# The last three stages of an eight-stage residual block as one program of ten slots

## What was changed

The three loops become one unrolled program of ten slots. In slot s, batch s is in stage 4 ("A"), batch s-1 in stage 5 ("M") and batch s-2 in stage 6 ("C"); slots 0, 1, 8 and 9 have fewer than three batches. Each engine goes through the three in a fixed order. Batch b is stored when its stage 6 is done. ScalarE normalises (with scale and bias per row), squares, and applies weight and bias of the group norm; GpSimd keeps the statistics only; VectorE multiplies by the group deviation. The gate work takes four tiles at once. The bias of stages 4 and 6 is a matmul of three bfloat16 rows with ones. Projections of 392 columns become one of 136 and one of 256. Some buffers are doubled or tripled.

```diff
+        def el_tensor(t):
...
+            turn_x("A", 0)
+            project_a("A", 0)
+            for sl in range(SLOTS):
+                a, mx, c = stages(sl)
+                if a is not None:
+                    base("A", a)
+                if c is not None:
+                    turn_x("C", c)
+                if a is not None:
+                    turn_gated("A", a)
+                if c is not None:
+                    project_a("C", c)
+                if a is not None:
+                    lora("A", a)
+                if sl + 1 < B:
+                    turn_x("A", sl + 1)
+                if c is not None:
+                    base("C", c)
+                if mx is not None:
+                    turn_mixed(mx)
+                if a is not None:
+                    turn_x("M", a)
+                if c is not None:
+                    turn_gated("C", c)
+                if sl + 1 < B:
+                    project_a("A", sl + 1)
+                if c is not None:
+                    lora("C", c)
+                if a is not None:
+                    project_mix(a)
+        def el_scalar(a):
+            def normal(kind, b):
...
+                for j in range(TILES):
+                    i = n % 3 * TILES + j
+                    ins = a.activation(lxn[n % 2][:, j, :], X[:, b * TILES + j, :], ACT.Identity,
+                                       bias=lnb[:, i:i + 1], scale=lrs[:, i:i + 1])
...
+            def squares(b):
+                need(a, s["cen"], b + 1)
+                a.activation(sq[:, :, :], hh[:, :, :], ACT.Square).then_inc(s["sq"], 1)
...
+            for sl in range(SLOTS):
+                la, mx, lc = stages(sl)
+                if lc is not None:
+                    turned("C", lc)
+                if la is not None:
+                    gates("A", la)
+                if mx is not None:
+                    tanh(mx)
+                if la is not None:
+                    gated("A", la)
+                if mx is not None:
+                    squares(mx)
+                if sl + 1 < B:
+                    normal("A", sl + 1)
+                    turned("A", sl + 1)
+                if la is not None:
+                    normal("M", la)
+                if mx is not None:
+                    root(mx)
+                if lc is not None:
+                    gates("C", lc)
+                if mx is not None:
+                    for k in range(KT):
+                        weighed(mx, k)
+                if la is not None:
+                    turned("M", la)
+                if lc is not None:
+                    gated("C", lc)
+                if mx is not None:
+                    normal("C", mx)
+        def el_vector(v):
...
+            def scale(b):
+                need(v, s["sd"], b + 1)
...
+                v.tensor_tensor(groups, groups, rs8[:, :].unsqueeze(2).to_broadcast(wide), ALU.mult).then_inc(s["gn"], 1)
...
+            for sl in range(SLOTS):
+                la, mx, lc = stages(sl)
+                if la is not None:
+                    gates1("A", la)
+                if mx is not None:
+                    before_tanh(mx)
+                if la is not None:
+                    gates2("A", la)
+                if mx is not None:
+                    centre(mx)
+                if sl + 1 < B:
+                    spread("A", sl + 1)
+                if la is not None:
+                    add("A", la)
+                    spread("M", la)
+                if mx is not None:
+                    variance(mx)
+                if lc is not None:
+                    gates1("C", lc)
+                if mx is not None:
+                    scale(mx)
+                if lc is not None:
+                    gates2("C", lc)
+                if mx is not None:
+                    add_mixed(mx)
+                    spread("C", mx)
+                if lc is not None:
+                    add("C", lc)
+        def el_sync(sp):
+            o = out.rearrange("b (h p o) e -> b p h (o e)", h=2, o=2)
+            for b in range(B):
+                need(sp, el["added"], UNIT["C", b] + 1)
+                sp.dma_start(o[b], X[:, b * TILES:(b + 1) * TILES, :].rearrange("p (h o) e -> p h (o e)", o=2)).then_inc(s_out, 16)
```

More of the change, by code:

```diff
@@ L143, in part @@
             return ap
-        bank = [ctx.enter_context(nc.psum_tensor(f"bank{i}", [P, 512], F32))[:, :] for i in range(8)]
+        banks = ctx.enter_context(nc.psum_tensor("bank", [P, 8 * 512], F32))[:, :]
+        bank = [banks[:, i * 512:(i + 1) * 512] for i in range(8)]
         s_w = {n: sem(f"s_{n}") for n in ("const", "late", "shared", "expert", "zrow", "turns")}
@@ L174, in build @@
         maxrow, written, stacked = ([sem(f"at_{n}{i}") for i in range(2)] for n in ("maxrow", "written", "stacked"))
-        lo = sems("lo", PREP + " biased read up lg chain ex gated tr gT lora")
-        mi = sems("mx", PREP + " prev biased pre chain th ve sd rs8 gn tr x")
+        el = sems("el", "stats aggr veps rstd xn xt xnT xa lg ex chain gated tr gT lora added bias "
+                  "proj pre th cen sq ve sd gn hT ev mixed")
         block = ctx.enter_context(nc.Block())
@@ L189, in stand @@
             eng.sem_inc(s_stood, 1)
[L191 to L229, removed]
@@ L1590, in lora_scalar @@
[L1590 to L1616, removed]
@@ L1694, in build @@
-        used[0] = 0
+        llg = part([P, TILES, LE])
+        ltop = part([P, TILES, 8])
+        lidx = part([P, TILES, 8], U32)
+        lidxf = part([P, TILES, 8])
+        ldiff = part([P, TILES, 1])
+        lex = part([P, TILES, 1])
+        lden = part([P, TILES, 1])
+        lgw = part([P, TILES, LK])
+        loh = part([P, TILES, LK, LE])
+        lgm = part([P, TILES, LE])
+        gxa = part([P, TILES, LR])
+        gT = part([LR, TILES * P])
         mr = part([P, TILES, RD])
@@ L1703, in build @@
         rs8 = part([P, TILES * G])
-        def mix_tensor(t):
-            s = mi
-            def project(b):
-                ln_tensor(t, s, b)
-                need(t, s["xnT"], (b + 1) * KT)
-                need(t, s["pre"], b)
+        newton = part([P, TILES * G])
+        lxn = [xn, part([P, TILES, E])]
+        lxnT = [xnT, part([P, KT, T]), part([P, KT, T])]
+        lmv = part([P, 3 * TILES, 2])
+        lrs = part([P, 3 * TILES])
+        lnm = part([P, TILES])
+        lnb = part([P, 3 * TILES])
@@ new lines, in build @@
+        bl_c = part([P, E], BF16)
+        bl_r = part([P, E])
+        bl_w = blh[:, 0:E // 2].bitcast(BF16)
+        AW = LR + LE
+        xa_ps = banks[:, 2 * 512:4 * 512].rearrange("p (h c) -> p h c", c=512)[:, :, 0:2 * AW].rearrange("p h (j c) -> p h j c", c=AW)
+        out_ps = banks[:, 4 * 512:6 * 512].rearrange("p (j e) -> p j e", e=E)
+        mix_ps = banks[:, 6 * 512:8 * 512].rearrange("p (j e) -> p j e", e=E)
+        SLOTS = B + 2
+        LN_AT, UNIT = {("A", 0): 0}, {}
+        for sl in range(SLOTS):
+            for kind, b in (("A", sl + 1), ("M", sl), ("C", sl - 1)):
+                if 0 <= b < B and (kind, b) not in LN_AT:
+                    LN_AT[kind, b] = len(LN_AT)
+            for kind, b in (("A", sl), ("C", sl - 2)):
+                if 0 <= b < B:
+                    UNIT[kind, b] = len(UNIT)
@@ new lines, in stages, with turn_x, project_a @@
+        def stages(sl):
+            return [b if 0 <= b < B else None for b in (sl, sl - 1, sl - 2)]
+        def el_tensor(t):
+            s = el
+            turned, gated = [0], [0]
+            def turn_x(kind, b):
+                n = LN_AT[kind, b]
+                need(t, s["xn"], n + 1)
+                need(t, s["xnT"], n * KT)
+                need(t, s["gT"], gated[0])
+                for k in range(KT):
+                    for j in range(TILES):
+                        m = t.transpose(bank[k][:, j * P:(j + 1) * P], lxn[n % 2][:, j, k * P:(k + 1) * P], ident[:, :])
+                    m.then_inc(s["xt"], 1)
+                turned[0] = n + 1
+            def project_a(kind, b):
+                n, u = LN_AT[kind, b], UNIT[kind, b]
+                need(t, s["xnT"], (n + 1) * KT)
+                need(t, s["gated"], u)
@@ new lines, in base @@
+            def base(kind, b):
+                n, u = LN_AT[kind, b], UNIT[kind, b]
+                need(t, s["added"], u)
+                need(t, s["bias"], 1)
+                for j in range(TILES):
+                    for k in range(KT):
+                        t.matmul(out_ps[:, j, :], lxnT[n % 3][:, k, j * P:(j + 1) * P], wl[:, k, 0:E],
+                                 start=(k == 0 and j % 2 == 0), stop=False, skip_group_check=True)
+                    t.matmul(out_ps[:, j, :], ones[0:3, :], bl_w[0:3, :], start=False, stop=False, skip_group_check=True)
@@ new lines, in turn_gated, with lora @@
+            def turn_gated(kind, b):
+                u = UNIT[kind, b]
+                need(t, s["gated"], u + 1)
+                need(t, s["xnT"], turned[0] * KT)
+                need(t, s["gT"], u)
```

(138 more changed lines are left out.)

343 lines of the change are left out of this document (98 added, 245 removed).

## What the kernel has to compute

```python
def _L1_ffn_ref(x, W, b, lora_A, lora_B, gate_w, gate_b):        # stages 4 and 6
    base = x_flat @ W.T + b
    logits = x_flat @ gate_w.T + gate_b
    topk_logits, topk_idx = jax.lax.top_k(logits, 2)             # 2 of 8
    gates = jax.nn.softmax(topk_logits, axis=-1)
    xA = jnp.einsum('nd,erd->ner', x_flat, lora_A)               # 8 adapters of rank 16
    delta_all = jnp.einsum('ner,eor->neo', xA, lora_B)
    ...
    return base + sum of the 2 chosen deltas * gates

def _L1_attn_ref(X, S_n, W_Q, hh_b, gn_weight, gn_bias):          # stage 5
    Q = jax.nn.relu(rope_rotate(X @ W_Q))                        # first 64 features turned
    H = jnp.tanh(Q + hh_b)
    out = group_norm_rows(H)                                     # 32 groups of 8
    out = jnp.swapaxes(out, -2, -1).reshape(B, T, C)
    return out
...
x = x + 0.5 * _L1_ffn_ref(_layernorm(x), ...)
x = x + _L1_attn_ref(_layernorm(x), ...)
x = x + 0.5 * _L1_ffn_ref(_layernorm(x), ...)
```

## Where the time went without the edit

| what | before |
|---|---|
| median of 3 runs | 2360.24 us (2359.19 to 2364.02) |
| the profiled execution, its time and its span | 2361.93 us, 2360.1 us |
| TensorE matmul (PE), busy share of the span | 86% |
| VectorE (DVE) | 55% |
| ScalarE (ACT) | 36% |
| GpSimd (POOL) | 33% |
| granted TensorE clock, mean | 0.936 |
| last VectorE work of the third stage | 1931.2 us |

### Its profile

How to read it: one execution, slowest core, us unless ns; L and a number is a source line. 1 busy time by engine, 2 the same in 40 slices (tenths; PEclk the granted TensorE clock), 3 DMA queues, 4 the chain that set the end, 5 groups by cost and what they waited for, 6 DMA issues and landing times.

```text
span 2360.1 us, 40496 instructions
## 1 busy us (share of the span) xinstructions
PE 2037.2 (86%) x9852; PEld 1282.3 (54%) x9853; DVE 1295.8 (55%) x3937; ACT 858.7 (36%) x2010; POOL 770.8 (33%) x811
## 2 busy tenths in 40 slices
PE   7999999999884899999998999999999986654464
PEld 4556777777442455555545556777777553343342
DVE  5542333333673777777745542333333667679775
ACT  1112333333552466666651112333333641122211
POOL 4776333334202111111104776333333012123221
PEclk9999999999997899999997999999999989967688
DMA  9523333332443333333306223333333530000001
GB/s 311 180 107 124 105 105 103 103 105 96 145 152 107 108 109 109 109 109 109 109 2 227 106 107 123 104 105 102 105 105 97 176 116 0 0 0 0 0 0 72
DMA packets 122849, 239.18 MB, mean 101 GB/s; under 512 B 21526, under 2 KB 88470, under 8 KB 120342
## 3 DMA queue, kind: packets, MB, share of 16 engines
q1 hardware_dynamic: 94102, 159.70, 22.4%
q0 software_dynamic: 27648, 77.89, 8.9%
q10 hardware_dynamic: 992, 0.27, 0.1%
HBM read 127.95 MB, written 109.45 MB: 101 GB/s over the span
## 4 chain that ended last, share of the span: by engine, by line
PE 68%; DVE 14%; issue 7%; POOL 5%; ACT 3%; DMA 2%; DVEq 1%; SPq 0%; ACTq 0%; POOLq 0%
PE bank L721 15%; PE bank L738 11%; PE bank L405 9%; PE bank L420 5%; POOL slots_in L986 4%; PE bank L1154 3%; PE bank L704 3%; PE bank L1553 3%; PE bank L731 3%; PE bank L1107 3%; PE bank L1075 2%; PE bank L1139 2%; PE bank L1184 1%; DVE work L1368 1%; PE bank L1085 1%
## 5 line engine op out<-in xcount | busy, mean ns | idle before, releaser
L836 POOL DMA_INDIRECT choices_out<-work x288 | 275.7, 957 | 464.7 <-DVE work L791 455.2
L721 PE MATMUL bank<-w,work 128*128 x1152 | 391.6, 462 | 0.0
L738 PE MATMUL bank<-w,work 88*128 x1152 | 296.0, 379 | 0.0
L1368 DVE TENSOR_REDUCE work<-bank 128x1 f32<-128x384 f32 (+3 forms) x352 | 221.3, 639 | 111.1 <-PE bank L1110 110.5
L1281 ACT ACTIVATE work<-bank 128x512 f32<-128x512 f32 (+1 forms) x352 | 192.9, 555 | 160.6 <-PE bank L1142 157.3
L721 PEld LDWEIGHTS bank<-w,work 128*128 128x128 f32 x1152 | 195.8, 190 | 65.4 <-issue 0.2
L405 PE MATMUL bank<-work,w 128*128 128x512 f32 x440 | 207.3, 623 | 1.5 <-ACT work L470 0.8
L738 PEld LDWEIGHTS bank<-w,work 88*128 88x128 f32 x1152 | 195.6, 190 | 15.8
L420 PE MATMUL bank<-ws,work 128*128 128x256 f32 (+1 forms) x768 | 195.4, 400 | 6.0 <-DVE work L668 6.0
L787 DVE TENSOR_TENSOR work<-work,bank 128x176 f32<-128x176 f32 x288 | 97.3, 338 | 187.1 <-ACT work L764 186.2
L755 ACT ACTIVATE work<-bank 128x256 f32<-128x256 f32 x288 | 110.6, 384 | 240.5 <-PE bank L704 221.7
(11 more groups left out here) (219 smaller groups left out, 3299.1 us busy)
## 6 DMA issues: line engine op xcount, KB each, us to landing
work<-slots_in SPq DMA_DIRECT2D x288, 136.0 KB, 2.1
work<-choices_out SPq DMA_DIRECT2D x64, 512.0 KB, 4.2
pieces<-work SPq DMA_DIRECT2D x96, 256.0 KB, 3.8
w<-pieces SPq DMA_DIRECT2D x64, 384.0 KB
w<-in_w SPq DMA_DIRECT2D x2, 5632.0 KB
w<-in_w SPq DMA_DIRECT2D x2, 2816.0 KB
choices_out<-work POOLq DMA_INDIRECT x288
X<-in_L_attn_x SPq DMA_DIRECT2D x8, 512.0 KB, 9.5
```

The source lines that it names most:

```text
L721: m = t.matmul(bank[2 + r % 2][:, 0:2 * I], xT[:, r % 2, k * P:(k + 1) * P], w13[:, k, bass.ds(expert[r] * (2 * I), 2 * I)], start=(k == 0 ...
L738: m = t.matmul(bank[6 + h][:, 0:E], hT[:, h, c * P:(c + 1) * P], w2[0:HK, c, bass.ds(expert[r - 2] * E, E)], start=(c == 0), stop=(c == 1))
L836: g.indirect_dma_start(YT[:, :], bass.IndirectOffsetOnAxis(yidx[:, (r - 2) % UNROLL:(r - 2) % UNROLL + 1], 0), ys[:, q, :], None).then_inc ...
L1368: v.tensor_reduce(nmx[:, n, hs[0]:hs[0] + len(hs)], max_bank(m, r)[:, 0:len(hs) * w].rearrange("p (h k) -> p h k", k=w), AX_X, ALU.max, ne ...
```

## Measured

Run time went down by 3.0%.

The changed kernel takes 2291.6 us (median of 4 runs, 2289.4 to 2294.3) against 2362.1 us (4 runs): a ratio of 0.970, with a 95% interval of 0.9685 to 0.972. It is 70.5 us faster.

The account below looks back on a forecast made before the run. No engine needs over 28 to 30 us a slot; 9 us of queue waits make 38.5. Six full slots (231), four partial (100), start and last store (12) give 343 us instead of 429: 2360 - 86 = 2274 us, range 2225 to 2315.

Parts of the forecast that it names:

- The additions on GpSimd: In the kernel before, a 0.16 us VectorE subtraction behind them took 0.85 us on average; removing them saves 2 x 1.4 us a batch.
- Shorter work on VectorE: Over the last three stages, VectorE's busy time per batch falls from 38.2 us to about 28 us.
- The waits of crossing queues: In each slot, fixed-order queues cross and make engines wait: 9 us, giving 38.5 us a slot.
- the six full slots: Slots with three batches at once, 38.5 us each: 231 us together.
- The order that was named as the risk: In ScalarE's queue the exponential stands behind stage 6's copy; counted among the 9 us of waits a slot.
- TensorE was put at 27 us a slot: TensorE's 30.5 us a batch at mean clock 0.80 are 24.5 at full clock, some 27 at 0.9.
- the way to a slower kernel: Thinly fed TensorE keeps half clock: 49 us work a slot, 55 with waits, about 2390 us; slower had chance 0.05.
- The four partial slots: Slots with fewer than three batches, at 16, 31, 35 and 18 us: 100 us together.
- start and last store: The first normalisation before the slots and the last store after them: 12 us together.

## Afterwards

### Why the prediction was right, and what it had wrong

The forecast was 2274 us, 2225 to 2315, faster; the time is 2291.6. Counted from the end of stage 3 to the end of the span (the stage time), 428.9 us have become 359.2, 69.7 less.

The main cause, half of this, is that GpSimd's additions of the biases are gone. Leaving them out of the kernel before, with nothing else changed, brought 37.6 us, 35.4 of them in the stage time (393.5 us); VectorE's subtraction beside such an addition takes 1.98 us instead of 0.16. That run has no biases at all; the changed kernel adds them by matmuls, whose cost lies in the next step.

With the whole change except three batches at once (one stage at a time, and the queues of stage 5 in an order made for that) the stage time was 365.7 us, 27.8 less again. Two things make this up. The end of the run, from the last addition on, is 3.2 us instead of 13.1, since the batches are stored early; issuing the stores after the last batch again made the changed kernel's stages 9.7 us longer. And stage 5, from the last addition of stage 4 to its own, is 129.0 us instead of 146.7. Of these 17.7 us, 12.6 lie ahead of its first addition: its first batch is prepared while stage 4 is still at work. No run undoes this alone, so its cause is read from the traces and not shown. Stages 4 and 6, each counted from the end of the stage ahead to its own last addition, hardly differ: 233.8 us together without the additions, 233.5 with the change.

Three batches at once brought the last 6.5 us, 365.7 to 359.2. These prices hold in this order of steps, and each stage time is that of one profile.

Point by point:

- *The additions on GpSimd were put at 2 x 1.4 us a batch, 22 us in all.* The mechanism was right and the size too small. The hold on VectorE's subtraction was priced right (22.0 us), but not a second one (a scaling in stage 5, 4.7 us), nor what a hold does to TensorE: its next four matmuls took 2.72 us instead of 1.58 after a longer idle time.
- *Shorter work on VectorE (38 to 28 us a batch) was to give the rest.* It fell to 25.5 us. But work off VectorE was not time off the kernel: with the three normalisations and the squares back on it, 5.4 us a slot, the kernel took 2288.0 us and a slot the same 41.0. In the changed kernel's queue order the move to ScalarE brought nothing that could be measured.
- *The waits of crossing queues were put at 9 us, a slot at 38.5.* This is the term that was mis-sized: the stage time was put at 343 us and is 359.2, and the six full slots took 247 us instead of 231, which is the whole of it. VectorE's waits are 14.8 us in a slot of 41.0. The order that was named as the risk is the one that costs: with exponential and tanh ahead of the copy of stage 6's transposes in ScalarE's queue, a slot is 37.5 us and the kernel 2269.1 us. In that order the stage time is 335.5 us, and three at once is worth 30.2 us and not 6.5. The longest single wait, 5.0 us for stage 6's adapter product, is free: with that product moved forward the kernel took 2288.5 us.
- *That the sum came so near is in part luck.* It took a slot as the busiest engine's work, put at 28 to 30 us, plus the waits. VectorE's work in a full slot was 25.1 us and its waits 5.8 us longer than forecast, so one error hid half of the other; and the work that the sum starts from does not set the slot, as the run with 5.4 us more of it shows.
- *TensorE was put at 27 us a slot at a clock of 0.9.* It is busy for 31.2 of 41.0 us at a clock of 0.83. The projection in two pieces and the bias as matmuls cost more than the one of 392 columns did: 8.9 us an outer batch ((28.9 + 24.0 + 40.7 + 31.0 + 17.8) / 16, the five groups' busy times) against 6.9 (110.7 / 16), in part for the lower clock. That the clock would stay at half, the way to a slower kernel, did not happen. Its figure, about 2390 us, does not follow from the terms given: six slots of 55 us with 100 and 12 us beside them make 2373.
- *The four partial slots were put at 100 us, start and last store at 12.* They are 96 (20.7 + 31.7 + 26.1 + 17.6) and 16 (13.0 to the first gate chain and 3.1 of store), so these two errors cancel.

My first explanation afterwards, that three at once is the whole gain, had a run on its side that met its number to 1 us: the same program with one stage at a time took 2389.6 us. It was wrong. That run had kept queue orders made for three at once, which cost stage 5 12 us a batch; ordered for its own use, one stage at a time takes 2297.5 us.

### What to carry to other kernels

A short instruction that takes ten times its usual time on one engine, next to a long one on another, is worth looking for before any restructuring: leave the long one out once, and see what the kernel does. When a program is pulled apart to price its overlap, its queues have to be ordered anew, or the price holds the cost of the wrong order. And a long wait is not yet a cost: swap two entries of one queue, and see whether the wait goes or only moves.

### What the runs showed of the hardware

- In these runs a longer wait upstream of TensorE was paid again in its clock. The changed kernel's eight transposes behind 3.7 us of idle time took 1.97 us at a granted clock of 0.50; with the normalisation and the squares back on VectorE they came after 2.65 us and took 1.39 us at 0.74, in other slots of that run 1.11 to 1.97. With one stage at a time, sixteen matmuls of the projection took 2.12 us at 1.00; with the gate chain in halves besides, TensorE stood idle for 2.34 us instead of 1.36 ahead of the transposes before them, and they took 3.79 us at 0.55. There 1.8 us more on VectorE became 3.5 us a batch.
- A VectorE subtraction of 2 elements was held for 1.8 us by a GpSimd addition of 1024 a row, and a maximum beside the same addition was not held at all (0.24 us for two). A scaling of 128 elements with one input was held: 1.01 us instead of 0.23.
- Eight stores of 512 KB beside the slots cost the slots nothing: 356.1 us from the end of stage 3 to the last addition with them, 355.9 with the stores after it.
- In the changed kernel a switch of ScalarE's function table costs the 1283 ns of the load. The normalisation that ends at 2105.94 us is followed by the load at 2105.96, and the load by the root at 2107.26, with nothing between. The Trainium skill ("ScalarE: Activation LUTs", section "What ACT_TABLE_LOAD costs") adds some 1380 ns of drain to each switch; no such gap is seen in this profile.
